# Four weight buffers with loads two experts ahead, and a gelu that stays in PSUM, in the mixture-of-experts stage of a small language model tower

## Chip, cores and metric

The kernel runs on one core of one Trainium2 chip. The metric is the device time in microseconds (us) of one execution. The median of three runs before the change is 1504.65 us (1501.33 to 1506.21).

## What is computed

Four sequences of 512 tokens (2048 tokens, 128 features) pass through a token embedding, a causal attention layer, a gated feed-forward layer, a second attention layer, and a mixture of 64 experts. Only the last part is touched by the change:

```python
logits = x @ router_w + router_b
probs = jax.nn.softmax(logits, axis=-1)
top_w, top_idx = jax.lax.top_k(probs, K)            # K = 42 of E = 64
top_w = jax.nn.softmax(top_w, axis=-1)
comb = jnp.zeros((N, E), x.dtype).at[jnp.arange(N)[:, None], top_idx].set(top_w)
h = jax.nn.gelu(jnp.einsum('td,edh->teh', xt, w1) + b1, approximate=False)   # 128 -> 256
y = jnp.einsum('teh,ehd->ted', h, w2) + b2                                   # 256 -> 128
out = jnp.einsum('ted,te->td', y, comb)
```

Every expert is computed for all 2048 tokens; `comb` holds a token's share of each expert, zero where the expert is not chosen.

## The kernel before

There is no scheduler: each engine's instruction stream is written out by hand and the engines meet at semaphores. Features lie on the 128 partitions, tokens along the free dimension. All data are fp32, and each product of matrices is made of three fp32r matmuls (`three`, lines 173 to 175): high part by high part, high by low, low by high.

**The expert stage** handles expert e in four steps, numbered m = 4e + k with k = 0 to 3. A step is one half of the 256 hidden features (k // 2) by 1024 of the 2048 tokens (k % 2). Names that the text uses:

- `rise(m)` on TensorE makes the hidden features of step m: 6 matmuls of 128x512 into a pair of PSUM banks, banks 4 and 5 for even k, 6 and 7 for odd k. It counts up `h_mm`.
- The gelu on ScalarE (line 544) reads the bank pair, adds the bias, writes the SBUF buffer `HG[k]`, and counts up `gelu`.
- `weigh(m)` on VectorE (line 890) multiplies `HG[k]` by the shares `CB` of this expert, in place, and counts up `scaled`.
- `hi_part(m)` on ScalarE (line 529) rounds `HG[k]` to its high part `HHI`; `lo_part(m)` on VectorE (line 886) subtracts that to get the low part `HLO` and counts up `hl`.
- `fall(m)` on TensorE multiplies both parts by the second weight matrix: 6 matmuls of 128x512 that add to banks 0 to 3. It counts up `down`.

TensorE's order is `rise(m)`, `fall(m - 3)`, `rise(m + 1)`, `fall(m - 2)` and so on (LAG = 3), thus 12 matmuls per step and 48 per expert. ScalarE's order is the gelu of m, then `hi_part(m - 1)`; VectorE's is `weigh(m)`, then `lo_part(m - 1)`.

**Weights.** SyncE loads expert e's weights (257 KB, line 230) into `WRAW[e % 2]` once `down` has reached 4e - 5, that is when `fall(4e - 6)` has ended, and right behind it the expert's shares (1 MB, one row of a DRAM table broadcast to 128 partitions, line 233) into `CB[e % 2]`. GpSimd splits the weights into `WHI` and `WLO`, in two halves of two instructions each (lines 321 and 324): the half for `rise`, which counts up `wsplit1`, then the half for `fall`, which counts up `wsplit2`. `rise(4e)` waits for `wsplit1`. Experts 0 and 1 are loaded and split ahead; the loops then take two experts per pass, so that 62 experts go through them.

Of the kernel before, what the change touches and what calls it, by code (L numbers as in the profile page):

```python
# [10 lines left out]
ALU = mybir.AluOpType  # L11
# [15 lines left out]
LAG = 3  # L27
PW = 256
# [12 lines left out]
def vocabulary_tower(nc, tok, consts, rows, cols, emb, vel_w2t, a0, gfc1t, gfc2t, gfc2b, ffn, a1, rw, rb, ew, eb2,  # L41
                     comb_dram, out):
    ctx = ExitStack()
    with ctx:
# [76 lines left out]
        WRAW = [fa(6144 + 514 * i, 514) for i in range(2)]  # L121
# [12 lines left out]
        WHI = [ra(4096 + 1024 * i, 512) for i in range(2)]  # L134
        WLO = [ra(4608 + 1024 * i, 512) for i in range(2)]
# [31 lines left out]
        wld = [sem(f"ld_expert{i}") for i in range(2)]  # L167
# [37 lines left out]
        def _(sp):  # L205
# [30 lines left out]
            weights(1, 1)  # L236

# [6 lines left out]
            def expert(e, i):  # L244


                sp.wait_ge(s["down"], 4 * e - 5)
                weights(e, i)
                sp.wait_ge(s["scaled"], 4 * (e - 1))
                shares(e, i)  # L250

            with sp.Fori(1, E // 2) as pair:
                expert(2 * pair, 0)
                expert(2 * pair + 1, 1)
# [8 lines left out]
        def _(pool):  # L263
# [63 lines left out]
            for e in range(2):  # L327
                pool.wait_ge(wld[e], 16)
                split_weights(e, e, 0)
                split_weights(e, e, 1)  # L330
            with pool.Fori(1, E // 2) as pair:
                for i in range(2):
                    e = 2 * pair + i
# [8 lines left out]
        def _(act):  # L342
# [204 lines left out]
            expert(1, 1)  # L547
            with act.Fori(1, E // 2) as pair:
                expert(2 * pair, 0)
                expert(2 * pair + 1, 1)  # L550
# [4 lines left out]
        def _(dve):  # L555
# [332 lines left out]
            def weigh(m, k, i):  # L888
                dve.wait_ge(s["gelu"], m + 1)
                V.tensor_tensor(HG[k % 4], HG[k % 4], CB[i][:, 1024 * (k % 2):1024 * (k % 2) + 1024], ALU.mult)\  # L890
                    .then_inc(s["scaled"], 1)

            def expert(e, i, first=False):
                for k in range(4):
# [5 lines left out]
                    weigh(m, k, i)  # L900
# [14 lines left out]
        def _(pe):  # L915
# [302 lines left out]
            def expert(e, i):  # L1218
                pe.wait_ge(s["wsplit1"], e + 1)
                for k in range(4):  # L1220
# [3 lines left out]
                    fall(4 * e + k - LAG, (k - LAG) % 4, i if k >= LAG else 1 - i)  # L1224
# [23 lines left out]
            expert(1, 1)  # L1248
# [76 lines left out]
```

## Time and profile before

| | before |
|---|---|
| median of three runs | 1504.65 us (1501.33 to 1506.21) |
| span of the profiled execution | 1506.2 us |
| TensorE, VectorE, ScalarE, GpSimd busy | 93%, 83%, 69%, 40% of the span |
| expert stage | from about 745 us to the end |
| granted TensorE clock, 760 to 1495 us | 1.00 of full speed |

The profiled execution's own time is its span of 1506.2 us, the upper end of the three runs and 1.5 us above their median. PE stands for TensorE's matmuls, PEld for its weight loads, DVE for VectorE, ACT for ScalarE, POOL for GpSimd, SP for SyncE; a small q behind a name is that engine's instruction queue. "Busy" of a matmul overlaps with the next one's, so the pace of TensorE is to be read from start to start.

### The profile page before, as it was taken

How to read it: one execution, taken by the hardware profiler on the slowest of the kernel's cores; microseconds unless marked ns; L12 is line 12 of the kernel's file. 1: busy time of each engine (PE TensorE's matmuls, PEld its weight loads, DVE VectorE, ACT ScalarE, POOL GpSimd, SP SyncE). 2: the span in 40 equal slices, each digit the busy share in tenths (PEclk: the TensorE clock that was granted, in tenths of full speed). 3: DMA queues.
4: the chain of work that ended last, by engine and by line, in shares of the span. 5: the costliest groups of instructions: out<-in, count | busy, mean ns of one | idle time of the engine just before them, and what ended most of it. 6: DMA issues, size and time to landing. Idle time of an engine off the chain costs nothing.

```text
span 1506.2 us, 22069 instructions
## 1 busy us (share of the span) xinstructions
PE 1406.3 (93%) x6710; PEld 1124.5 (75%) x6710; DVE 1254.7 (83%) x1900; ACT 1035.6 (69%) x1688; POOL 605.3 (40%) x501
## 2 busy tenths in 40 slices
PE   5899999878899999998699999999999999999998
PEld 4788888666688888887477777777777777777776
DVE  5688888576588888886899899898999998998988
ACT  5677777554477677775677777777777777777776
POOL 0333333234333433333044455444555444555443
PEclk9899999889699999998799999999999999999999
DMA  6000000000000000000123322223322223323222
GB/s 247 15 2 0 0 0 0 1 17 0 0 1 1 0 0 0 0 0 1 43 105 110 129 109 105 105 105 117 126 105 105 105 105 122 122 105 105 105 106 97
DMA packets 21676, 94.76 MB, mean 63 GB/s; under 512 B 2960, under 2 KB 3472, under 8 KB 13200
## 3 DMA queue, kind: packets, MB, share of 16 engines
q1 hardware_dynamic: 21648, 94.42, 17.3%
q8 instruction: 14, 0.23, 0.1%
q14 instruction: 14, 0.11, 0.0%
HBM read 92.83 MB, written 1.57 MB: 63 GB/s over the span
## 4 chain that ended last, share of the span: by engine, by line
PE 65%; POOL 12%; DMA 12%; DVE 7%; issue 2%; ACT 1%; POOLq 0%; SPq 0%; DVEq 0%; ACTq 0%
PE banks L173 15%; PE banks L174 14%; PE banks L175 14%; DMA arena_f<-in_ew 11%; POOL arena_f32r L324 6%; PE banks L1032 6%; POOL arena_f32r L321 5%; PE banks L1055 4%; PE banks L1057 3%; PE banks L1051 3%; DVE arena_f L785 3%; PE banks L952 1%; PE banks L959 1%; PE banks L967 1%; DVE arena_f L858 1%
## 5 line engine op out<-in xcount | busy, mean ns | idle before, releaser
L890 DVE TENSOR_TENSOR arena_f<-arena_f 128x1024 f32<-128x1024 f32 x256 | 339.3, 1326 | 60.5 <-ACT arena_f L544 56.7
L544 ACT ACTIVATE arena_f<-banks,arena_f 128x1024 f32<-128x1024 f32 x252 | 282.7, 1122 | 128.4 <-PE banks L175 128.3
L886 DVE TENSOR_TENSOR arena_f32r<-arena_f,arena_f32r 128x1024 fp32r<-128x1024 f32 x256 | 349.8, 1366 | 16.2 <-ACT arena_f32r L529 7.2
L173 PE MATMUL banks<-arena_f32r 128*128 128x512 f32 (+3 forms) x860 | 343.2, 399 | 6.5 <-DVE arena_f32r L886 2.7
L321 POOL TENSOR_TENSOR arena_f32r<-arena_f,constants 128x256 fp32r<-128x256 f32 x128 | 177.4, 1386 | 397.7 <-DMA arena_f<-in_ew 397.7
L174 PE MATMUL banks<-arena_f32r 128*128 128x512 f32 (+3 forms) x860 | 330.0, 384 | 0.0
L175 PE MATMUL banks<-arena_f32r 128*128 128x512 f32 (+3 forms) x860 | 326.9, 380 | 0.0
L529 ACT ACTIVATE arena_f32r<-arena_f 128x1024 fp32r<-128x1024 f32 x256 | 271.6, 1061 | 71.1 <-PE banks L175 69.6
L279 POOL TENSOR_TENSOR arena_f<-arena_f,small 128x512 f32<-128x512 f32 (+2 forms) x192 | 175.3, 935 | 329.2 <-DVE small L704 329.1
L173 PE MATMUL banks<-normed_hi,arena_f32r 128*128 128x512 f32 (+1 forms) x598 | 248.3, 415 | 47.2 <-POOL arena_f32r L324 30.1
L175 PE MATMUL banks<-normed_hi,arena_f32r 128*128 128x512 f32 (+1 forms) x598 | 239.8, 401 | 0.0
L174 PE MATMUL banks<-normed_lo,arena_f32r 128*128 128x512 f32 (+1 forms) x598 | 239.5, 400 | 0.0
L692 DVE TENSOR_TENSOR arena_f32r<-banks,arena_f32r 128x512 fp32r<-128x512 f32 (+3 forms) x264 | 152.2, 587 | 69.1 <-ACT arena_f32r L427 68.4
L427 ACT ACTIVATE arena_f32r<-banks 128x512 fp32r<-128x512 f32 (+3 forms) x264 | 131.5, 518 | 103.4 <-PE banks L1032 103.2
L324 POOL TENSOR_TENSOR arena_f32r<-arena_f,arena_f32r 128x256 fp32r<-128x256 f32 x128 | 194.9, 1523 | 10.0
L173 PEld LDWEIGHTS banks<-arena_f32r 128*128 128x128 f32 x860 | 161.8, 188 | 47.5 <-issue 4.6
L173 PEld LDWEIGHTS banks<-normed_hi,arena_f32r 128*128 128x128 f32 x598 | 114.7, 192 | 98.5 <-ACT arena_f L544 56.3
L175 PEld LDWEIGHTS banks<-arena_f32r 128*128 128x128 f32 x860 | 161.8, 188 | 32.2
L174 PEld LDWEIGHTS banks<-arena_f32r 128*128 128x128 f32 x860 | 162.1, 188 | 28.9 <-issue 0.5
L431 ACT ACTIVATE arena_f<-banks,small 128x512 f32<-128x512 f32 (+3 forms) x256 | 154.1, 608 | 0.0
L697 DVE TENSOR_REDUCE small<-banks 128x1 f32<-128x512 f32 (+3 forms) x256 | 146.3, 582 | 2.9 <-PE banks L1057 2.9
L175 PEld LDWEIGHTS banks<-normed_hi,arena_f32r 128*128 128x128 f32 x598 | 114.3, 191 | 27.9
(178 smaller groups left out, 1725.5 us busy)
## 6 DMA issues: line engine op xcount, KB each, us to landing
arena_f<-comb SPq DMA_DIRECT2D x63, 1024.0 KB, 4.8
arena_f<-in_ew SPq DMA_DIRECT2D x64, 257.0 KB, 2.7
arena_f<-in_ffn SPq DMA_DIRECT2D x1, 4630.5 KB, 21.7
arena_f<-in_a SPq DMA_DIRECT2D x1, 2048.0 KB, 10.8
arena_f<-in_tok SPq DMA_DIRECT2D x1, 1024.0 KB, 4.7
arena_f<-in_a SPq DMA_DIRECT2D x1, 1024.0 KB, 7.6
out<-residual SPq DMA_DIRECT2D x2, 512.0 KB, 2.7
comb<-arena_f SPq DMA_DIRECT2D x1, 512.0 KB, 4.2
```

What stands on the lines that cost most here:

```text
L173: pe.matmul(o, w_hi, x_hi, start=start, stop=False, **kw)
L174: pe.matmul(o, w_hi, x_lo, start=False, stop=False, **kw)
L175: return pe.matmul(o, w_lo, x_hi, start=False, stop=stop, **kw)
L279: nc.gpsimd.tensor_tensor(PB[i][:, c, 0:w[c]], PB[i][:, c, 0:w[c]], RDEN[:, 4 * i + c:4 * i + c + 1].to_broadcast([128, w[c]]), ALU.mult). ...
L321: nc.gpsimd.tensor_tensor(WHI[i][:, c], WRAW[i][:, c], ONE.to_broadcast([128, 256]), ALU.mult)\
L324: nc.gpsimd.tensor_tensor(WLO[i][:, c], WRAW[i][:, c], WHI[i][:, c].bitcast(F32), ALU.subtract)\
L431: A(PB[i][:, c, 0:w[c]], bank(SBANK[c])[:, 0:w[c]], ACT.Exp, bias=NMAX[:, 4 * i + c:4 * i + c + 1], accum_out=DEN[:, 4 * i + c:4 * i + c + ...
L529: A(HHI[k % 2], HG[k % 4], ACT.Copy).then_inc(s["hh"], 1)
L544: g = A(HG[k % 4], bank(4 + 2 * (k % 2), 2), ACT.Gelu, bias=WRAW[i][:, 512 + k // 2:513 + k // 2])
L692: V.tensor_tensor(PTLO[j % 2][:, lo[j]:512], bank(3 + j % 2)[:, lo[j]:512], PTHI[j % 2][:, lo[j]:512].bitcast(F32), ALU.subtract).then_inc ...
L886: V.tensor_tensor(HLO[k % 2], HG[k % 4], HHI[k % 2].bitcast(F32), ALU.subtract).then_inc(s["hl"], 1)
L890: V.tensor_tensor(HG[k % 4], HG[k % 4], CB[i][:, 1024 * (k % 2):1024 * (k % 2) + 1024], ALU.mult)\
```

## The change

Weights get four buffers instead of two, raw and split, and each engine's loop takes four experts per pass. SyncE loads expert e + 2 when it handles expert e, and its wait is now for `down` at 4e - 4 (`fall(4e - 5)` has ended) where it was 4e - 5; the shares of expert e are issued right behind, as before. GpSimd splits four experts ahead of the loops, and in them both halves of an expert wait for its load and for the buffer's previous user only. The gelu is written back to the PSUM bank pair from which it was read, and `weigh` reads it there and writes `HG[k]`. So the bank pair is free for `rise(m + 2)` when `scaled` has counted step m, where it was free at `gelu`. The gelu waits no more for `HG[k]` to be free.

```diff
+NW = 4
-        WRAW = [fa(6144 + 514 * i, 514) for i in range(2)]
+        WRAW = [fa(6144 + 514 * i, 514) for i in range(NW)]
-        WHI = [ra(4096 + 1024 * i, 512) for i in range(2)]
-        WLO = [ra(4608 + 1024 * i, 512) for i in range(2)]
+        WHI = [ra(4096 + 1024 * i, 512) for i in range(NW)]
+        WLO = [ra(4608 + 1024 * i, 512) for i in range(NW)]
...
             weights(0, 0)
             weights(1, 1)
+            sp.wait_ge(s["res0"], B)
+            weights(2, 2)
+            weights(3, 3)
...
-            def expert(e, i):
-                sp.wait_ge(s["down"], 4 * e - 5)
-                weights(e, i)
-                sp.wait_ge(s["scaled"], 4 * (e - 1))
-                shares(e, i)
+            def ahead(e, j):
+                sp.wait_ge(s["down"], 4 * e - 4)
+                weights(e + 2, j)
+                sp.wait_ge(s["scaled"], 4 * e - 4)
+                shares(e, j % 2)
...
-            with sp.Fori(1, E // 2) as pair:
-                expert(2 * pair, 0)
-                expert(2 * pair + 1, 1)
+            with sp.Fori(0, E // 4 - 1) as four:
+                for j in range(4):
+                    ahead(4 * four + 2 + j, j)
+            for e in (E - 2, E - 1):
+                sp.wait_ge(s["scaled"], 4 * e - 4)
+                shares(e, e % 2)
...
-            for e in range(2):
+            for e in range(NW):
                 pool.wait_ge(wld[e], 16)
                 split_weights(e, e, 0)
                 split_weights(e, e, 1)
...
-                    pool.wait_ge(wld[i], 8 * (e - i) + 16)
-                    pool.wait_ge(s["h_mm"], 4 * e - 4)
+                    pool.wait_ge(wld[i], 4 * (e - i) + 16)
+                    pool.wait_ge(s["down"], 4 * e - 12)
                     split_weights(e, i, 0)
-                    pool.wait_ge(s["down"], 4 * e - 4)
                     split_weights(e, i, 1)
...
                     act.wait_ge(s["h_mm"], m + 1)
-                    act.wait_ge(s["hl"], m - 3)
-                    g = A(HG[k % 4], bank(4 + 2 * (k % 2), 2), ACT.Gelu, bias=WRAW[i][:, 512 + k // 2:513 + k // 2])
-                    g.then_inc(s["gelu"], 1)
+                    rise = bank(4 + 2 * (k % 2), 2)
+                    A(rise, rise, ACT.Gelu, bias=WRAW[i][:, 512 + k // 2:513 + k // 2]).then_inc(s["gelu"], 1)
...
                 dve.wait_ge(s["gelu"], m + 1)
-                V.tensor_tensor(HG[k % 4], HG[k % 4], CB[i][:, 1024 * (k % 2):1024 * (k % 2) + 1024], ALU.mult)\
+                g = HG[k % 4] if first else bank(4 + 2 * (k % 2), 2)
+                V.tensor_tensor(HG[k % 4], g, CB[i][:, 1024 * (k % 2):1024 * (k % 2) + 1024], ALU.mult)\
                     .then_inc(s["scaled"], 1)
...
-                if not isinstance(m, int) or m >= 2:
+                if not isinstance(m, int) or m >= 6:
+                    pe.wait_ge(s["scaled"], m - 1)
+                elif m >= 2:
                     pe.wait_ge(s["gelu"], m - 1)
```

On TensorE, at the start of an expert in the loop, the instructions before the change are these (`normed_hi` and `normed_lo` are the stage's input, `arena_f32r` holds split weights and the hidden parts; the first six matmuls are a `rise`, what follows the wait for `hl` is a `fall`):

```order
L1200 ISA [waits wsplit1]
L173 MATMUL banks<-normed_hi,arena_f32r 128x512 [waits gelu]
L174 MATMUL banks<-normed_lo,arena_f32r 128x512
L175 MATMUL banks<-normed_hi,arena_f32r 128x512
L173 MATMUL banks<-normed_hi,arena_f32r 128x512
L174 MATMUL banks<-normed_lo,arena_f32r 128x512
L175 MATMUL banks<-normed_hi,arena_f32r 128x512
L1209 REGISTER_ALU
L173 MATMUL banks<-arena_f32r 128x512 [waits hl]
```

At the same place TensorE has, after the change:

```order
L1206 ISA [waits wsplit1]
L174 MATMUL banks<-normed_hi,arena_f32r 128x512 [waits scaled]
L175 MATMUL banks<-normed_lo,arena_f32r 128x512
L176 MATMUL banks<-normed_hi,arena_f32r 128x512
L174 MATMUL banks<-normed_hi,arena_f32r 128x512
L175 MATMUL banks<-normed_lo,arena_f32r 128x512
L176 MATMUL banks<-normed_hi,arena_f32r 128x512
L1217 REGISTER_ALU
L174 MATMUL banks<-arena_f32r 128x512 [waits hl]
```

No matmul moved: the first matmul of a `rise` waits for the multiply where it waited for the gelu, and the wait for the weights stands where it stood.

On GpSimd, the four split instructions of one expert in the loop, before (`arena_f` is the raw buffer, `arena_f32r` the split one, `pair` the wait of the second instruction for the first):

```order
L335 ISA [waits ld_expert0]
L321 TENSOR_TENSOR arena_f32r<-arena_f,constants 128x256 [waits h_mm]
L323 ISA
L324 TENSOR_TENSOR arena_f32r<-arena_f,arena_f32r 128x256 [waits pair]
L321 TENSOR_TENSOR arena_f32r<-arena_f,constants 128x256 [waits down]
L323 REGISTER_ALU
L324 TENSOR_TENSOR arena_f32r<-arena_f,arena_f32r 128x256 [waits pair]
```

And after:

```order
L341 ISA [waits ld_expert2]
L327 TENSOR_TENSOR arena_f32r<-arena_f,constants 128x256 [waits down]
L329 ISA
L330 TENSOR_TENSOR arena_f32r<-arena_f,arena_f32r 128x256 [waits pair]
L327 TENSOR_TENSOR arena_f32r<-arena_f,constants 128x256
L329 REGISTER_ALU
L330 TENSOR_TENSOR arena_f32r<-arena_f,arena_f32r 128x256 [waits pair]
```

The four instructions are the same; the wait between the two halves is gone, and the one ahead of the first half is for a `fall` of the expert four back.

## Rows read from the trace of the kernel before

**Rows 1.** The page's part 1: busy time, share of the span and instructions.

```profile
PE 1406.3 (93%) x6710; PEld 1124.5 (75%) x6710; DVE 1254.7 (83%) x1900; ACT 1035.6 (69%) x1688; POOL 605.3 (40%) x501
```

**Rows 2.** Busy time in 760 to 1495 us: length, engines (instructions), PEclk, DMA share, GB/s.

```profile
760.00:1495.00 735.00, 704.88 (x2974) 552.31 (x2974) 663.52 (x497) 540.55 (x497) 362.38 (x247) 1.00 0.30 109
```

**Rows 3.** Waits in 760 to 1495 us: total us, times, longest.

```profile
POOL arena_f32r L321 <- DMA arena_f<-in_ew: 355.8, 61, 6.5
...
PE banks L173 <- POOL arena_f32r L324: 30.1, 62, 0.6
```

**Rows 4.** SP's queue in order of time: start us, us, what (weights L230, shares L233).

```profile
755.08 0.36 SPq L230 DMA_DIRECT2D arena_f<-in_ew  x1
...
1111.14 0.33 SPq L230 DMA_DIRECT2D arena_f<-in_ew  x1
1111.75 0.33 SPq L233 DMA_DIRECT2D arena_f<-comb  x1
...
1479.04 0.33 SPq L230 DMA_DIRECT2D arena_f<-in_ew  x1
```

**Rows 5.** The page's part 6: DMA issues, KB each, median us to landing.

```profile
arena_f<-comb SPq DMA_DIRECT2D x63, 1024.0 KB, 4.8
arena_f<-in_ew SPq DMA_DIRECT2D x64, 257.0 KB, 2.7
```

**Rows 6.** PE in order of time over one expert, 1105 to 1118 us.

```profile
1105.48 0.39 PE L174 MATMUL banks<-normed_lo,arena_f32r 128*128 128x512 f32 x1
...
1109.19 0.39 PE L175 MATMUL banks<-normed_hi,arena_f32r 128*128 128x512 f32 x1
...
1113.59 0.39 PE L173 MATMUL banks<-normed_hi,arena_f32r 128*128 128x512 f32 x1
...
1116.14 0.39 PE L175 MATMUL banks<-arena_f32r 128*128 128x512 f32 x1
...
1117.06 0.49 PE L173 MATMUL banks<-normed_hi,arena_f32r 128*128 128x512 f32 x1 [0.53 <-POOL arena_f32r L324]
...
1117.39 0.39 PE L174 MATMUL banks<-normed_lo,arena_f32r 128*128 128x512 f32 x1
```

**Rows 7.** POOL in order of time: the second split instruction of that expert.

```profile
1115.34 1.59 POOL L324 TENSOR_TENSOR arena_f32r<-arena_f,arena_f32r 128x256 fp32r<-128x256 f32 x1
```

**Rows 8.** ACT in order of time: the gelu behind the rise that ended near 1109 us.

```profile
1109.63 1.12 ACT L544 ACTIVATE arena_f<-banks,arena_f 128x1024 f32<-128x1024 f32 x1 [0.34 <-PE banks L175]
```

**Rows 9.** DVE in order of time: two multiplies and a low part.

```profile
1110.78 1.23 DVE L890 TENSOR_TENSOR arena_f<-arena_f 128x1024 f32<-128x1024 f32 x1 [0.24 <-ACT arena_f L544]
...
1114.94 1.40 DVE L886 TENSOR_TENSOR arena_f32r<-arena_f,arena_f32r 128x1024 fp32r<-128x1024 f32 x1
...
1119.99 1.25 DVE L890 TENSOR_TENSOR arena_f<-arena_f 128x1024 f32<-128x1024 f32 x1 [0.43 <-ACT arena_f L544]
```

**Rows 10.** Groups by form in 760 to 1495 us: busy us, mean ns, idle before.

```profile
L886 DVE TENSOR_TENSOR arena_f32r<-arena_f,arena_f32r 128x1024 fp32r<-128x1024 f32 x249 | 341.2, 1370 | 15.9 <-ACT arena_f32r L529 7.0
L890 DVE TENSOR_TENSOR arena_f<-arena_f 128x1024 f32<-128x1024 f32 x248 | 329.6, 1329 | 55.7 <-ACT arena_f L544 55.6
L544 ACT ACTIVATE arena_f<-banks,arena_f 128x1024 f32<-128x1024 f32 x249 | 279.3, 1122 | 128.1 <-PE banks L175 128.1
L529 ACT ACTIVATE arena_f32r<-arena_f 128x1024 fp32r<-128x1024 f32 x248 | 263.1, 1061 | 66.7 <-PE banks L175 66.7
```

**Rows 11.** DVE and POOL in order of time, second attention layer: multiply-like instruction reading PSUM.

```profile
569.92 1.04 POOL L279 TENSOR_TENSOR arena_f<-arena_f,small 128x512 f32<-128x512 f32 x1 [0.41 <-DVE small L704]
570.16 0.69 DVE L692 TENSOR_TENSOR arena_f32r<-banks,arena_f32r 128x512 fp32r<-128x512 f32 x1 [0.32 <-ACT arena_f32r L427]
```

**Rows 12.** POOL's last split ahead of the loops, DVE around it, in order of time.

```profile
715.49 0.64 POOL L324 TENSOR_TENSOR arena_f32r<-arena_f,arena_f32r 128x256 fp32r<-128x256 f32 x1
...
714.97 0.58 DVE L838 TENSOR_SCALAR arena_f<-arena_f 128x256 f32<-128x256 f32 x1
...
716.96 0.29 DVE L838 TENSOR_SCALAR arena_f<-arena_f 128x256 f32<-128x256 f32 x1
```

More of the change, by code:

```diff
@@ L166, in vocabulary_tower @@
         s = {k: sem(k) for k in names}
-        wld = [sem(f"ld_expert{i}") for i in range(2)]
+        wld = [sem(f"ld_expert{i}") for i in range(NW)]
         cbd = [sem(f"ld_comb{i}") for i in range(2)]
@@ L330, in _ @@
                 split_weights(e, e, 1)
-            with pool.Fori(1, E // 2) as pair:
-                for i in range(2):
-                    e = 2 * pair + i
-                    pool.wait_ge(wld[i], 8 * (e - i) + 16)
-                    pool.wait_ge(s["h_mm"], 4 * e - 4)
+            with pool.Fori(1, E // NW) as four:
+                for i in range(NW):
+                    e = NW * four + i
+                    pool.wait_ge(wld[i], 4 * (e - i) + 16)
+                    pool.wait_ge(s["down"], 4 * e - 12)
                     split_weights(e, i, 0)
-                    pool.wait_ge(s["down"], 4 * e - 4)
                     split_weights(e, i, 1)
@@ L542, in expert @@
                     act.wait_ge(s["h_mm"], m + 1)
-                    act.wait_ge(s["hl"], m - 3)
-                    g = A(HG[k % 4], bank(4 + 2 * (k % 2), 2), ACT.Gelu, bias=WRAW[i][:, 512 + k // 2:513 + k // 2])
-                    g.then_inc(s["gelu"], 1)
+                    rise = bank(4 + 2 * (k % 2), 2)
+                    A(rise, rise, ACT.Gelu, bias=WRAW[i][:, 512 + k // 2:513 + k // 2]).then_inc(s["gelu"], 1)
                     hi_part(m - 1, k + 3)
[L547 to L550, printed above, removed]
+            for e in range(1, NW):
+                expert(e, e)
+            with act.Fori(1, E // NW) as four:
+                for i in range(NW):
+                    expert(NW * four + i, i)
             hi_part(4 * E - 1, 3)
@@ L886, in lo_part, with weigh @@
                 V.tensor_tensor(HLO[k % 2], HG[k % 4], HHI[k % 2].bitcast(F32), ALU.subtract).then_inc(s["hl"], 1)
-            def weigh(m, k, i):
+            def weigh(m, k, i, first):
                 dve.wait_ge(s["gelu"], m + 1)
-                V.tensor_tensor(HG[k % 4], HG[k % 4], CB[i][:, 1024 * (k % 2):1024 * (k % 2) + 1024], ALU.mult)\
+                g = HG[k % 4] if first else bank(4 + 2 * (k % 2), 2)
+                V.tensor_tensor(HG[k % 4], g, CB[i][:, 1024 * (k % 2):1024 * (k % 2) + 1024], ALU.mult)\
                     .then_inc(s["scaled"], 1)
@@ L899, in expert @@
                         dve.wait_ge(cbd[i], 8 * (e + i))
-                    weigh(m, k, i)
+                    weigh(m, k, i, first)
                     if not (first and k == 0):
@@ L1223, in expert @@
                     rise(4 * e + k, k, i)
-                    fall(4 * e + k - LAG, (k - LAG) % 4, i if k >= LAG else 1 - i)
+                    fall(4 * e + k - LAG, (k - LAG) % 4, i if k >= LAG else (i - 1) % NW)
             pe.wait_ge(s["x_lo"], 4 * NC)
@@ L1247, in _ @@
             pe.wait_ge(s["comb_b"], NC)
-            expert(1, 1)
-            with pe.Fori(1, E // 2) as pair:
-                expert(2 * pair, 0)
-                expert(2 * pair + 1, 1)
+            for e in range(1, NW):
+                expert(e, e)
+            with pe.Fori(1, E // NW) as four:
+                for i in range(NW):
+                    expert(NW * four + i, i)
             for m in range(4 * E - LAG, 4 * E):
-                fall(m, m % 4, 1, last=m >= 4 * E - 2)
+                fall(m, m % 4, NW - 1, last=m >= 4 * E - 2)
 def kernel(**inputs):
```

## The prediction

> **What bounds the kernel now.** I read the page's busy shares first: TensorE is busy for 93% of the span and VectorE for 83% [rows 1], which says where to look, not what waits for what. Then the busy times of the expert stage alone, 760 to 1495 us: TensorE 704.9 of 735 us at a granted clock of 1.00 (the 2.4 GHz level), VectorE 663.5, ScalarE 540.6, GpSimd 362.4 [rows 2]. TensorE is the fullest, and not full. The waits of the same stretch name what is missing: 62 times, once per expert of the loops, the first matmul of an expert waits for GpSimd's second split instruction, and GpSimd's first one has itself waited 355.8 us in total for the weights to land [rows 3]. So the loop runs SyncE, DMA, GpSimd, TensorE, SyncE.
>
> One expert in order of time shows the size. From 1105.48 (second matmul of the expert) to 1116.14 (its last, the 48th) TensorE starts 46 further matmuls in 10.66 us, 0.2317 us each and with no hole [rows 6]; 48 of them are 11.12 us. Then the next one starts at 1117.06 instead of 1116.37, and the one after it at 1117.39 instead of 1117.29: a hole of 0.79 us. It ends 0.13 us after GpSimd's instruction of 1115.34 to 1116.93 [rows 7]. The mean over all passes comes from SyncE: the first load of the loops is issued at 755.08 and the 62nd at 1479.04 [rows 4], thus 723.96 / 61 = 11.868 us per expert. The hole is on average 11.868 - 11.124 = 0.744 us, and 62 of them are 46.1 us. Within an expert nothing else holds TensorE, so this is all that can be had without fewer matmuls.
>
> **Loads and splits two experts ahead.** The load of expert e + 2 is now issued in the third step of expert e - 1, that is 2.5 experts or 28 us ahead of its `rise`. Landing takes 2.7 us [rows 5], and even four split instructions at the 1.59 us of [rows 7] add 6.4: ready some 19 us early. The wait ahead of the split (`down` of the expert four back) is met by then, since the same count released the load. Term: -46.1 us.
>
> **Shares come later.** SyncE's wait is one `fall` further on, and the shares stand behind it in the queue. In the trace they are issued at 1111.75 [rows 4], land 4.8 us later at 1116.55 [rows 5], and the first multiply that reads them starts at 1119.99 [rows 9]: 3.44 us to spare. The new issue is one step later, 12 x 0.2317 = 2.78 us, and the expert begins up to 0.79 us earlier. What is left is -0.13 us at such a boundary: the first multiply of an expert waits about 0.1 us for its shares. Behind it on VectorE stands `lo_part` of the step before. Does TensorE notice? Take the step whose `rise` starts its last matmul at 1109.19 [rows 6]: gelu from 1109.63 to 1110.75 [rows 8], multiply from 1110.78 to 1112.01 [rows 9]. TensorE needs the bank pair for the `rise` whose first matmul starts at 1113.59 [rows 6], its weights loaded one matmul earlier, at 1113.36. So the new wait for `scaled` has 1.35 us of slack. `fall` of that step needs the low part, made from 1114.94 to 1116.34 [rows 9] while GpSimd was active; without the hole its weights would be loaded at 1116.37 + 5 x 0.2317 = 1117.53, slack 1.2 us. A delay of 0.1 us is covered by both; if that cover were gone it would cost 62 x 0.1 = 6 us. Term: 0.
>
> **The gelu in PSUM.** No row shows ScalarE writing PSUM. The gelu lasts 1.122 us and `hi_part` 1.061, together 2.18 of a step of 2.78 [rows 10], so the gelu may grow by 0.6 us before ScalarE is the slowest engine, and shrinking it gains nothing. The nearest rows, both 128x1024 on ScalarE, bound it at 1.06 and 1.12; for the worst case I let reading and writing one bank take turns, which would double the instruction to about 2.2. I take 1.12. Term: 0.
>
> **The multiply from PSUM.** It is a two-input instruction with one input in PSUM. The nearest row is the attention layer's 128x512 form, 0.69 us while GpSimd worked all through it [rows 11]; twice that is 1.38 us, an upper end with the fixed part counted twice, at which VectorE would need 4 x 1.38 + 4 x 1.37 = 11.0 us per expert. The SBUF form takes 1.23 us with GpSimd idle [rows 9] and 1.329 on average [rows 10]. I take 1.23, since the PSUM row shows no slowing. VectorE's load per expert is then 4 x 1.23 + 4 x 1.37 = 10.4 us (today 4 x 1.329 + 4 x 1.370 = 10.8), below the 11.12 of TensorE. The average difference hides what matters: VectorE's slow spells were the two steps in which GpSimd split weights.
>
> On that spell the Trainium skill has a rule ("SBUF — State Buffer", section Who interferes with whom): a VectorE instruction with at most one SBUF input does not contend with GpSimd, one with two does. The trace agrees on the first half by the 0.69 us row. With the rule VectorE needs 10.4 us per expert, without it 10.8; both leave TensorE the bound, so by either the sum is the same.
>
> **Start and end.** GpSimd splits two more experts ahead of the loops. They follow the split that ends at 716.1 us [rows 12], so some 5 us more run beside VectorE's routing work. A routing instruction beside a split took 0.58 us, alone 0.29 [rows 12]; one such and little else of that kind is left by then, for what follows reads one SBUF tensor. I take +0.4 us, with 0 and +1.5 as the ends. SyncE's new wait for `res0` is met before the second attention layer begins, and what is queued behind it (the shares' DRAM table) waits for a later event anyway: 0. The tail behind the last expert is unchanged.
>
> **The sum.** 1506.2 - 46.1 + 0.4 = 1460.5 us for an execution like the profiled one. The median of the runs is 1.5 us below that execution, so I predict 1459 us, 3.0% less.
>
> **The rivals.**
>
> *VectorE becomes the bound* (7%). For it: it is the second fullest engine, has 0.3 us per expert to spare over today's load, and gets a new wait for shares. If the multiply gained nothing from GpSimd and cost x more for PSUM, its load would be 10.8 + 4x; with x = 0.15 and the 0.1 us wait that is 11.5 us per expert, (11.868 - 11.5) x 62 = 23 us kept, 1483 us. It decides from x = 0.06 on, where load and wait reach 11.12. Against it: 0.69 us in [rows 11]. The Trainium skill speaks for it ("Perfetto Trace Analysis", section Optimizing Scalar/DVE Operations): the fixed part of a VectorE instruction is about 60 ns on SBUF and about 125 on PSUM. By those figures x would be 0.065, an estimate, and only together with unrelieved contention would VectorE come level with TensorE.
>
> *The shares or another wait take the hole's place* (5%). The shares have lost all their spare time, and each further microsecond of landing is one at the start of every expert, as SyncE's issue hangs on TensorE. But it is felt only beyond 1.35 us: a landing of 4.8 + 1.2 = 6.0 us. At 6.8 us the whole gain would be gone, 1505 us; at 6.4 it is half, 1482. Against it: the 63 landings have a median of 4.8 and the weights travel ahead of them today too.
>
> *The gelu in place is slow, and the kernel slower than before* (5%). The place is ScalarE; the gelu doubles to 2.2 us, with `hi_part` 3.26 us per step or 13.0 per expert, 1506.2 + 62 x (13.0 - 11.87) = 1578 us. It decides on the sign from 2.97 - 1.06 = 1.91 us per gelu, and eats some of the gain from 1.72. Against it: nothing in the trace has ScalarE slower for where its data lie (1.122 from PSUM, 1.061 from SBUF). I give 3% to the slower side and 2% to a lesser loss, near 1475.
>
> *The change does not do what it says* (1%), or the matmuls lose pace as TensorE has no rest any more and PSUM more traffic (2%). The granted clock is 1.00 through 11 us without a hole, so I see no sign of it; a clock of 0.94 would bring the time back to 1506.
>
> **How the numbers follow.** The forecast has 80%, with its own range of 1455 to 1466: the span of the three runs before is 5 us, and the start may cost 1 more. A measurement of this kernel can tell about 0.3%, 4.5 us, from no change. Faster: 80 + 7 + 4 (shares, most cases) + 2 (gelu) + 1 = 94%. The same: 2%. Slower: 4% (gelu 3, the rest 1). The range must reach into the partial cases a little: 1454 to 1470.
>
> **What would show it.** The first matmul of an expert has no wait for GpSimd and loads are issued 11.12 us apart. GpSimd waits for landings as before, off TensorE's path. TensorE is busy all through the expert stage. VectorE's multiply reads `banks` in about 1.23 us and shows a small wait for the shares' DMA once per expert; the low parts keep their slow spells. The gelu stays near 1.1 us. The prediction is wrong if TensorE waits for `scaled` or `hl`, if loads come more than 11.3 us apart, or if the routing stage grows by more than 1.5 us.

## The result, and the profile after

| | before | after |
|---|---|---|
| median of six runs | 1506.84 us (1501.33 to 1511.51) | 1458.43 us (1455.94 to 1469.09) |
| ratio after / before | | 0.9693, 95% interval 0.9659 to 0.9728 |
| span of the profiled execution | 1506.2 us | 1467.3 us |

The change makes the kernel 3.1% faster by the ratio, which is taken over all twelve runs; 1459 us was predicted. The profiled execution of the changed kernel is its slowest of six (1469.09 us), which has a reason outside the change and is taken apart below. The time of a run is 1.8 to 1.9 us above its span in all six runs after, so times are compared with times below, and spans with spans.

The page's part 1 (busy time, share, instructions) and, of part 4, the chain that ended last by engine; the last line is that chain in the kernel before:

```profile
PE 1396.9 (95%) x6710; PEld 1135.8 (77%) x6710; DVE 1212.3 (83%) x1900; ACT 1028.0 (70%) x1688; POOL 460.4 (31%) x501
...
PE 89%; DVE 8%; ACT 1%; DMA 1%; issue 1%; POOL 0%; DVEq 0%; SPq 0%; ACTq 0%
```

```profile
PE 65%; POOL 12%; DMA 12%; DVE 7%; issue 2%; ACT 1%; POOLq 0%; SPq 0%; DVEq 0%; ACTq 0%
```

GpSimd and the loads, 12% each before, have all but gone from that chain, and GpSimd is busy for 145 us less than in [rows 1] with the same 501 instructions. The expert stage in one window, answering to [rows 2]:

```profile
760.00:1455.00 695.00, 694.53 (x2999) 561.56 (x2998) 625.17 (x500) 536.95 (x501) 213.29 (x240) 1.00 0.31 116
```

TensorE is busy for 694.5 of 695 us; before it was 704.9 of 735. VectorE has 70 us of idle time. SyncE's queue gives the pace (weights are line 231 now, shares line 234):

```profile
764.62 0.36 SPq L231 DMA_DIRECT2D arena_f<-in_ew  x1
...
786.86 0.33 SPq L231 DMA_DIRECT2D arena_f<-in_ew  x1
787.37 1.16 SPq L234 DMA_DIRECT2D arena_f<-comb  x1
...
1009.99 0.33 SPq L231 DMA_DIRECT2D arena_f<-in_ew  x1
1010.50 0.33 SPq L234 DMA_DIRECT2D arena_f<-comb  x1
...
1421.43 0.33 SPq L231 DMA_DIRECT2D arena_f<-in_ew  x1
```

From the first load of the loops to the 60th: (1421.43 - 764.62) / 59 = 11.13 us per expert, where [rows 4] gave 11.868. The waits in 760 to 1460 us (total us, times, longest), answering to [rows 3]:

```profile
POOL arena_f32r L327 <- DMA arena_f<-in_ew: 449.8, 56, 41.4
...
DVE arena_f L896 <- DMA arena_f<-comb: 7.0, 15, 2.3
...
PE banks L174 <- DVE arena_f L896: 0.5, 1, 0.5
```

The 62 waits of TensorE for GpSimd are gone, and GpSimd's own wait for landings has grown to 449.8 us: it is done early, and nobody waits for it (41.4 us of that wait are one, behind the four experts that were split ahead). What is new are 15 waits of VectorE for the shares, 7.0 us in all, and one of TensorE behind them. The groups by form in 800 to 1400 us (busy us, mean ns, idle before), answering to [rows 10]:

```profile
L891 DVE TENSOR_TENSOR arena_f32r<-arena_f,arena_f32r 128x1024 fp32r<-128x1024 f32 x216 | 281.4, 1303 | 27.0 <-ACT arena_f32r L534 20.1
L896 DVE TENSOR_TENSOR arena_f<-banks,arena_f 128x1024 f32<-128x1024 f32 x216 | 264.5, 1225 | 31.5 <-ACT banks L549 17.5 <-DMA arena_f<-comb 4.3
L549 ACT ACTIVATE banks<-banks,arena_f 128x1024 f32<-128x1024 f32 x216 | 235.3, 1089 | 66.4 <-PE banks L176 66.4
...
L327 POOL TENSOR_TENSOR arena_f32r<-arena_f,constants 128x256 fp32r<-128x256 f32 x108 | 118.5, 1097 | 400.5 <-DMA arena_f<-in_ew 378.7 <-PE banks L176 21.8
L330 POOL TENSOR_TENSOR arena_f32r<-arena_f,arena_f32r 128x256 fp32r<-128x256 f32 x108 | 75.7, 701 | 8.5
```

The multiply takes 1.225 us from PSUM (1.329 from SBUF before), the low parts 1.303 (1.370), the gelu 1.089 (1.122). GpSimd's two kinds of split instruction take 1.10 and 0.70 us; in the same 600 us of the kernel before they took 1.41 and 1.55.

**Where the 38.9 us between the two profiled executions come from.** The first instruction of the routing stage is the same in both traces, and nothing that the change adds on VectorE or TensorE lies ahead of it; before, then after:

```profile
708.28 0.39 DVE L833 TENSOR_TENSOR arena_f<-banks,arena_f 128x256 f32<-128x256 f32 x1
```

```profile
712.90 0.39 DVE L838 TENSOR_TENSOR arena_f<-banks,arena_f 128x256 f32<-128x256 f32 x1
```

Up to there the execution after is 4.62 us longer; from there to the end it is 754.4 us against 797.9, thus 43.5 shorter, and 4.6 - 43.5 is the difference of 38.9. The 4.6 us lie in stages whose matmuls did not change, and they go with the granted clock. The window of 300 to 420 us (PEclk is the third number from the end) in the kernel before, in the one after, and in an experiment below (`four_buffers_only`) whose streams ahead of the experts are those of after:

```profile
300.00:420.00 120.00, 98.36 (x396) 76.08 (x397) 83.55 (x118) 59.17 (x129) 45.20 (x36) 0.81 0.02 6
```

```profile
300.00:420.00 120.00, 97.43 (x380) 76.07 (x380) 80.53 (x116) 58.11 (x131) 45.75 (x35) 0.77 0.03 10
```

```profile
300.00:420.00 120.00, 99.54 (x431) 76.73 (x430) 88.09 (x122) 63.67 (x139) 46.57 (x37) 0.87 0.03 10
```

More matmuls get done in the same 120 us the higher the clock: 380, 396 and 431 at 0.77, 0.81 and 0.87. The experiment reached the same routing instruction at 702.17 us, earlier than both. The six runs of after say the same: mean granted clocks of 0.960 and 0.961 go with 1469.09 and 1464.97 us, 0.967 to 0.971 with 1455.94 to 1459.09. That the clock is the cause is read from these figures; no run set it by itself. So the median of the runs is the measure of the change, and a pair of traces is compared from the routing stage on.

### The profile page after: what moved, and what is told of

It reads as the page before. It is cut to its first block, busy times and chain, and to the rows that moved or that the text cites. A ratio compares the mean times of both kernels' runs of the same rounds, so it can differ in the third digit from the quotient of the medians.

```text
span 1467.3 us, 21612 instructions
## 1 busy us (share of the span) xinstructions
PE 1396.9 (95%) x6710; PEld 1135.8 (77%) x6710; DVE 1212.3 (83%) x1900; ACT 1028.0 (70%) x1688; POOL 460.4 (31%) x501
## 4 chain that ended last, share of the span: by engine, by line
PE 89%; DVE 8%; ACT 1%; DMA 1%; issue 1%; POOL 0%; DVEq 0%; SPq 0%; ACTq 0%
PE banks L174 22%; PE banks L175 22%; PE banks L176 22%; PE banks L1038 6%; PE banks L1061 4%; PE banks L1063 3%; PE banks L1057 3%; DVE arena_f L790 3%; PE banks L958 1%; PE banks L965 1%; PE banks L973 1%; DVE arena_f L863 1%; PE banks L1059 1%; DMA arena_f<-comb 0%; PE banks L997 0%
## 5 line engine op out<-in xcount | busy, mean ns | idle before, releaser
L891 DVE TENSOR_TENSOR arena_f32r<-arena_f,arena_f32r 128x1024 fp32r<-128x1024 f32 x256 | 332.1, 1297 | 32.2 <-ACT arena_f32r L534 24.1
L896 DVE TENSOR_TENSOR arena_f<-banks,arena_f 128x1024 f32<-128x1024 f32 x252 | 308.6, 1225 | 39.6 <-ACT banks L549 20.8
L549 ACT ACTIVATE banks<-banks,arena_f 128x1024 f32<-128x1024 f32 x252 | 274.5, 1089 | 77.2 <-PE banks L176 77.1
L327 POOL TENSOR_TENSOR arena_f32r<-arena_f,constants 128x256 fp32r<-128x256 f32 x128 | 136.2, 1064 | 479.0 <-DMA arena_f<-in_ew 449.8
L174 PE MATMUL banks<-normed_hi,arena_f32r 128*128 128x512 f32 (+1 forms) x598 | 243.7, 408 | 18.4 <-DVE arena_f32r L809 10.4
L175 PEld LDWEIGHTS banks<-normed_lo,arena_f32r 128*128 128x128 f32 x598 | 115.4, 193 | 24.7
```

Source lines behind the costliest of these rows:

```text
L174: pe.matmul(o, w_hi, x_hi, start=start, stop=False, **kw)
L175: pe.matmul(o, w_hi, x_lo, start=False, stop=False, **kw)
L327: nc.gpsimd.tensor_tensor(WHI[i][:, c], WRAW[i][:, c], ONE.to_broadcast([128, 256]), ALU.mult)\
L549: A(rise, rise, ACT.Gelu, bias=WRAW[i][:, 512 + k // 2:513 + k // 2]).then_inc(s["gelu"], 1)
L891: V.tensor_tensor(HLO[k % 2], HG[k % 4], HHI[k % 2].bitcast(F32), ALU.subtract).then_inc(s["hl"], 1)
L896: V.tensor_tensor(HG[k % 4], g, CB[i][:, 1024 * (k % 2):1024 * (k % 2) + 1024], ALU.mult)\
```

## The experiments

The theory carried into them: the whole gain is the hole of 0.744 us per expert, and what remains is TensorE at 48 x 0.2317 = 11.12 us. The rivals: part of the gain is the relief of VectorE by PSUM, not the load two experts ahead; and the shares' later wait has no slack, so that a little more would undo the gain. All ratios are to the kernel before on the same chip: a median of 1506.23 us (13 runs) for the first four kernels, 1507.41 (7 runs) for the last four.

**four_buffers_only: the buffers and early loads alone.** The changed kernel, with the gelu and the multiply as they were before.

```diff
-                    rise = bank(4 + 2 * (k % 2), 2)
-                    A(rise, rise, ACT.Gelu, bias=WRAW[i][:, 512 + k // 2:513 + k // 2]).then_inc(s["gelu"], 1)
+                    act.wait_ge(s["hl"], m - 3)
+                    g = A(HG[k % 4], bank(4 + 2 * (k % 2), 2), ACT.Gelu, bias=WRAW[i][:, 512 + k // 2:513 + k // 2])
+                    g.then_inc(s["gelu"], 1)
...
-                g = HG[k % 4] if first else bank(4 + 2 * (k % 2), 2)
-                V.tensor_tensor(HG[k % 4], g, CB[i][:, 1024 * (k % 2):1024 * (k % 2) + 1024], ALU.mult)\
+                V.tensor_tensor(HG[k % 4], HG[k % 4], CB[i][:, 1024 * (k % 2):1024 * (k % 2) + 1024], ALU.mult)\
...
-                if not isinstance(m, int) or m >= 6:
-                    pe.wait_ge(s["scaled"], m - 1)
-                elif m >= 2:
+                if not isinstance(m, int) or m >= 2:
                     pe.wait_ge(s["gelu"], m - 1)
```

> The changed kernel with its four buffers and early loads, but with the gelu written to SBUF and multiplied there, as before. Theory (the gain is the weights' early arrival alone): no wait of TensorE for GpSimd, 11.12 us per expert, a ratio of 0.969 to the kernel before, about 1459 us; GpSimd's split instructions stay at 1.4 to 1.5 us and VectorE at 10.8 us per expert. Rival (VectorE needs the relief that the multiply from PSUM gives): VectorE falls behind in the steps beside the splits, TensorE waits for hl or gelu, over 11.2 us per expert and over 1466 us.

Measured: 1463.01 us median of four runs (1453.99 to 1468.64), ratio 0.972 (0.9656 to 0.9785). The window of its expert stage, and VectorE's groups by form in 800 to 1400 us:

```profile
765.00:1440.00 675.00, 675.00 (x2915) 545.75 (x2914) 642.72 (x487) 529.34 (x487) 341.14 (x237) 1.00 0.32 118
```

```profile
L896 DVE TENSOR_TENSOR arena_f<-arena_f 128x1024 f32<-128x1024 f32 x216 | 299.2, 1385 | 18.5 <-DMA arena_f<-comb 11.7 <-ACT arena_f L549 5.3
L892 DVE TENSOR_TENSOR arena_f32r<-arena_f,arena_f32r 128x1024 fp32r<-128x1024 f32 x217 | 295.8, 1363 | 8.2 <-ACT arena_f32r L534 8.1
```

TensorE has no hole at all, at 11.12 us per expert. The two VectorE instructions of a step take 1.385 + 1.363 = 2.75 us of its 2.78 (queued ones overlap a little in the records, and the engine is busy for 642.7 of 675 us): nearly full, and yet not the bound. It waits for the shares 41 times, 14.4 us in all, and TensorE does not notice. The rival, over 11.2 us per expert without the relief of VectorE, is refuted; the median lies between the two forecasts (1459 and over 1466), and the pace decides.

**psum_gelu_only: the gelu in PSUM alone.** The kernel before, two buffers, its late load and its old waits, with the three edits of the diff above turned round. If the early load is what makes the gain, this one gains nothing.

> The kernel before with two buffers and its old loads, but with the gelu kept in PSUM and multiplied from there. Theory A (only the moment at which an expert's first weights are split counts): in the changed kernel's trace split instructions beside a multiply take 0.6 to 0.8 us and beside a low part up to 1.77, against 1.30 and 1.59 before, so the first two end 0.6 to 1.6 us earlier and the hole of 0.74 us shrinks to 0 to 0.2 us: 1460 to 1473 us. Theory B (the two buffers must go for any gain): the hole stays, 1500 to 1507 us.

Measured: 1463.32 us (1462.29 to 1464.23, four runs), ratio 0.9721 (0.9676 to 0.9766). The other half of the change, without the first, gives the whole gain too. The load is as late as before; this is what follows it in the trace, on SyncE, GpSimd and TensorE:

```profile
1113.37 0.33 SPq L230 DMA_DIRECT2D arena_f<-in_ew  x1
...
1116.30 0.61 POOL L321 TENSOR_TENSOR arena_f32r<-arena_f,constants 128x256 fp32r<-128x256 f32 x1 [7.55 <-DMA arena_f<-in_ew]
1116.99 0.74 POOL L324 TENSOR_TENSOR arena_f32r<-arena_f,arena_f32r 128x256 fp32r<-128x256 f32 x1
...
1118.61 0.39 PE L173 MATMUL banks<-normed_hi,arena_f32r 128*128 128x512 f32 x1
```

The pair of splits that `rise` needs ends at 1117.73, 4.36 us behind the issue and 0.88 us ahead of TensorE's matmul at 1118.61. In the kernel before the load is issued at 1111.14 [rows 4] and the pair ends at 1116.93 [rows 7], 5.79 us behind it. The way from the issue to the split weights has shrunk by 1.43 us, nearly twice the hole, and all of it is GpSimd's: the landing takes as long as before (2.93 us from the issue to GpSimd's start, 2.82 before), the pair 1.43 us instead of 2.97. Theory A of the expectation holds: beside the multiply that reads only one operand from SBUF, GpSimd runs at 0.6 to 0.74 us per instruction, where the same pair in the kernel before took 1.30 and 1.59:

```profile
1113.96 1.30 POOL L321 TENSOR_TENSOR arena_f32r<-arena_f,constants 128x256 fp32r<-128x256 f32 x1 [5.80 <-DMA arena_f<-in_ew]
```

VectorE at that time, in `psum_gelu_only`:

```profile
1115.77 1.22 DVE L890 TENSOR_TENSOR arena_f<-banks,arena_f 128x1024 f32<-128x1024 f32 x1 [0.20 <-ACT banks L544]
...
1117.18 1.63 DVE L885 TENSOR_TENSOR arena_f32r<-arena_f,arena_f32r 128x1024 fp32r<-128x1024 f32 x1 [0.19 <-ACT arena_f32r L529]
```

GpSimd's instruction of 1116.30 stands beside the multiply, and both take their short time (0.61 and 1.22). The low part at 1117.18 reads two operands from SBUF, and it takes 1.63 us. Over the loop this kernel takes 11.13 us per expert (62 loads from 756.96 to 1435.86 us).

**early_load: two buffers, the same slow splits, and a load that comes earlier.** The kernel before, where SyncE waits only for `scaled` (the multiply of the last step of expert e - 2, whose gelu was the last to read the buffer), and not for `down`. The added wait for `wsplit2` keeps the loop's first load from a buffer that is still to be split.

```diff
             def expert(e, i):
-                sp.wait_ge(s["down"], 4 * e - 5)
-                weights(e, i)
                 sp.wait_ge(s["scaled"], 4 * (e - 1))
+                weights(e, i)
                 shares(e, i)
...
+            sp.wait_ge(s["wsplit2"], 1)
```

> The kernel before with two buffers and the gelu in SBUF; SyncE issues weights and shares of expert e when the multiplies of expert e - 2 are done, instead of waiting for a fall one and a half steps later. The issue comes some 4.9 us earlier (1106.1 instead of 1111.1 in the trace of before), the hole is 0.74. Theory A (only the arrival counts): no hole, 11.12 us per expert, ratio 0.969, about 1459 us. Rival (four buffers are needed, as GpSimd's second half holds the queue or VectorE falls behind): a hole of 0.2 us or more remains, over 1471 us.

Measured: 1461.89 us (1457.38 to 1462.88, four runs), ratio 0.9708 (0.9659 to 0.9756). Again 11.12 us per expert and no hole:

```profile
765.00:1440.00 675.00, 675.00 (x2915) 546.01 (x2914) 652.47 (x486) 529.11 (x487) 342.66 (x244) 1.00 0.32 117
```

GpSimd is as busy as in `four_buffers_only` (342.7 us of 675 against 341.1), and its two kinds of split take 1.26 and 1.55 us, so that they are still slow: the lead of the load did it. The load of an expert is now issued 9.2 us ahead of the expert's first matmul, where `psum_gelu_only`, with the old wait and no hole, has 5.2: 3.9 us earlier, or 1.4 steps. Neither more buffers nor PSUM is needed for the 46 us. **two_buffers_all** puts the edits of these two together (two buffers, early load, gelu in PSUM).

> The kernel before with two buffers, loads and shares issued when the multiplies of expert e - 2 are done, and the gelu kept in PSUM: the two small edits of the earlier runs together. Theory (TensorE's 48 matmuls of 0.2317 us are the floor, any of the edits reaches it): 11.12 us per expert, and the routing stage is 0.45 us shorter than with four splits ahead, 1457 to 1460 us. Rival (edits add up): under 1450 us.

Measured: 1462.86 us (1456.87 to 1466.52, four runs), ratio 0.9706 (0.9647 to 0.9765), TensorE again without a hole at 11.1 us per expert. It is the same time with half of the weight buffers.

**shares_later: one step of the shares' slack taken away.** The changed kernel, with SyncE's wait ahead of the shares one step further on.

```diff
-                sp.wait_ge(s["scaled"], 4 * e - 4)
+                sp.wait_ge(s["down"], 4 * e - 3)
                 shares(e, j % 2)
```

> The changed kernel with the shares of expert e issued one step (2.78 us) later. The first multiply of an expert then waits about 2.9 us for them. Theory (the new wait of TensorE for the multiply has 1.35 to 1.6 us of slack, and what goes beyond it stands on the path once per expert): 1.3 to 1.6 us more per expert, 1540 to 1555 us. Rival 1 (VectorE catches up, nothing shows): 1459 us. Rival 2 (no slack, the whole wait counts): 1458 + 62 x 2.9 = 1638 us.

Measured: 1514.91 us (1510.92 to 1525.54, ten runs), ratio 1.0076 (1.0049 to 1.0103): the whole gain is gone. Against the kernel before it is 0.8% slower, which is outside the interval but too little to count as more than the same time. The theory said 1540 to 1555 us, and both rivals (1459 and 1638) are further off. The waits in 765 to 1440 us, and one expert on SyncE, VectorE, ScalarE and TensorE:

```profile
DVE arena_f L896 <- DMA arena_f<-comb: 124.6, 56, 2.5
...
PEld banks L174 <- DVE arena_f L896: 62.6, 56, 1.3
...
PE banks L174 <- DVE arena_f L896: 38.7, 56, 0.9
```

```profile
1005.79 0.33 SPq L231 DMA_DIRECT2D arena_f<-in_ew  x1
1008.56 0.33 SPq L234 DMA_DIRECT2D arena_f<-comb  x1
...
1009.57 1.52 DVE L891 TENSOR_TENSOR arena_f32r<-arena_f,arena_f32r 128x1024 fp32r<-128x1024 f32 x1 [0.19 <-ACT arena_f32r L534]
1009.82 1.09 ACT L549 ACTIVATE banks<-banks,arena_f 128x1024 f32<-128x1024 f32 x1 [0.28 <-PE banks L176]
...
1013.37 1.22 DVE L896 TENSOR_TENSOR arena_f<-banks,arena_f 128x1024 f32<-128x1024 f32 x1 [2.28 <-DMA arena_f<-comb]
...
1014.65 0.50 PE L174 MATMUL banks<-normed_hi,arena_f32r 128*128 128x512 f32 x1 [0.71 <-DVE arena_f L896]
```

The multiply starts with the landing of the shares, at 1013.37, 4.8 us behind their issue as in [rows 5]; every first multiply of an expert waits for them, 124.6 / 56 = 2.2 us, and the rise that needs its bank pair waits for the multiply. An expert takes 12.08 us over the loop, 0.96 more than 11.12.

The wait was forecast at 2.9 us and came out at 2.2, for a reason that stands in the two queues. In the changed kernel the shares are issued 0.51 us behind the weights of the same pass (1009.99 and 1010.50 above), here 2.77 us behind them (1005.79 and 1008.56). So the edit moved their issue by 2.26 us and not by a step of 2.78. Counted from the end of the gelu (1009.82 + 1.09 = 1010.91) the multiply comes 2.46 us later, and VectorE's low part, slow beside GpSimd, covers the first 0.2 of them. Undelayed, a multiply starts 0.03 us behind its gelu (1110.75 and 1110.78 in the kernel before), so the delay is 2.43 us and costs TensorE 0.96: the slack of the wait for `scaled` is 1.47 us, where the prediction worked out 1.35 by the same reading.

**shares_first: the slack given back.** The changed kernel, with shares issued ahead of the weights and by their own wait alone.

```diff
             def ahead(e, j):
-                sp.wait_ge(s["down"], 4 * e - 4)
-                weights(e + 2, j)
                 sp.wait_ge(s["scaled"], 4 * e - 4)
                 shares(e, j % 2)
+                sp.wait_ge(s["down"], 4 * e - 4)
+                weights(e + 2, j)
```

> The changed kernel with SyncE's two waits and loads in the other order: the shares of expert e as soon as the multiplies of expert e - 2 are done, then the wait for the fall and the weights of expert e + 2. The shares are then issued some 7 us earlier. Theory (the late shares are covered by slack, but for one landing that was 2.3 us late and cost TensorE 0.74 us): VectorE waits for no shares, no hole in the loops, 11.12 us per expert, 1455 to 1460 us, not to be told from the changed kernel. Rival (the waits for shares cost something all along): 0.1 us per expert, 6 us less than the changed kernel.

Measured: 1462.06 us (1453.53 to 1468.21, four runs), ratio 0.9696 (0.9624 to 0.9768). No wait for shares is left and no hole (11.11 us per expert), and the time can't be told from that of the changed kernel, though it lies 2 us above the 1455 to 1460 that were expected: the change left the shares late, and it costs nothing.

**fewer_psum and fewer_sbuf: what PSUM is worth when TensorE is not the bound.** Both leave out the third matmul of each `fall` (the weights' low part by the hidden features' high part), so that an expert has 40 matmuls, 9.3 us. Both issue shares first and have four buffers; the first has the gelu in PSUM, the second the edits of `four_buffers_only`.

```diff
-                    ins = three(pe, bank(c), WHI[i][:, f], WLO[i][:, f], HHI[k % 2][:, h], HLO[k % 2][:, h], False, last,
-                                skip_group_check=True)
+                    pe.matmul(bank(c), WHI[i][:, f], HHI[k % 2][:, h], start=False, stop=False, skip_group_check=True)
+                    ins = pe.matmul(bank(c), WHI[i][:, f], HLO[k % 2][:, h], start=False, stop=last, skip_group_check=True)
```

> The kernel with the shares issued first, and with the third matmul of each fall left out (low part of the second weight matrix by the high part of the hidden features), so that TensorE has 40 instead of 48 matmuls per expert, 9.27 us. It shows what bounds next with the multiply from PSUM. Theory (VectorE is next): durations 4 x 1.225 + 4 x 1.30 = 10.1 us, back to back about 0.09 less each, so 9.4 to 10.1 us per expert and 1350 to 1395 us. Rival (the chain rise, gelu, multiply, rise, or ScalarE at 8.6 us bounds): over 10.3 us.

> The same with 40 matmuls per expert (the third matmul of each fall left out), but with the gelu written to SBUF and multiplied there. Theory (the PSUM part relieves VectorE, hidden as long as TensorE is the bound): durations 4 x 1.384 + 4 x 1.363 = 11.0 us, back to back 10.3 to 11.0 us per expert, 1407 to 1450 us, 40 to 55 us more than with PSUM. Rival (the PSUM part is worth nothing on VectorE): within 5 us of the PSUM form.

Measured: 1347.87 us (1340.24 to 1354.00, four runs), ratio 0.8955 (0.8889 to 0.902), and 1442.61 us (1431.75 to 1446.78, four runs), ratio 0.9561 (0.9492 to 0.9629). Window of 800 to 1300 us and VectorE's groups, of `fewer_psum` and then of `fewer_sbuf`:

```profile
800.00:1300.00 500.00, 500.00 (x2145) 397.25 (x2144) 500.00 (x430) 442.26 (x430) 189.27 (x214) 1.00 0.41 140
...
L891 DVE TENSOR_TENSOR arena_f32r<-arena_f,arena_f32r 128x1024 fp32r<-128x1024 f32 x215 | 274.0, 1275 | 0.0
L896 DVE TENSOR_TENSOR arena_f<-banks,arena_f 128x1024 f32<-128x1024 f32 x215 | 260.1, 1210 | 0.0
```

```profile
800.00:1300.00 500.00, 450.96 (x1837) 335.85 (x1835) 500.00 (x368) 392.10 (x367) 248.34 (x184) 1.00 0.35 120
...
L892 DVE TENSOR_TENSOR arena_f32r<-arena_f,arena_f32r 128x1024 fp32r<-128x1024 f32 x184 | 268.3, 1458 | 0.0
L896 DVE TENSOR_TENSOR arena_f<-arena_f 128x1024 f32<-128x1024 f32 x184 | 261.5, 1421 | 0.0
```

With the multiply from PSUM, 500 us hold 2145 matmuls, 40 x 500 / 2145 = 9.32 us per expert. TensorE's own floor would be 40 x 0.2317 = 9.27, and VectorE is busy for 500 of 500 us, so that both are at their limit there. With the multiply from SBUF they hold 1837, 10.9 us per expert, and VectorE bounds it. PSUM is worth 1.6 us per expert there, 95 us in the medians, and nothing in the kernel with 48 matmuls, where `four_buffers_only` and the changed kernel have the same pace. Of the forecasts that of the SBUF form held; that of the PSUM form was a little too high (9.4 to 10.1 us per expert, 1350 to 1395 us), and so the difference was forecast at 40 to 55 us, about half of what it is. The four durations were taken from the kernels with 48 matmuls; here VectorE's instructions are slower than that in the SBUF form (1.458 and 1.421 us, where 1.363 and 1.384 were taken) and shorter in the PSUM form (1.275 and 1.210 for 1.30 and 1.225).

## Why the prediction was right, point by point

- **The number, 1459 us.** The term of 46 us was right, and the last 0.6 us are luck. The sum is the median of three runs less 45.7 us; from the median of six runs before it would have been 1461.1, and the six runs after lie between 1455.94 and 1469.09. By its interval the ratio stands for a gain of 41 to 51 us. The prediction also took the span of 1506.2 us for the time of the slowest of three runs (1506.21). With 1.8 us between time and span, as after the change, that can't be the same execution; the slip drops out of the sum, since the difference to the median was taken off again.
- **The hole, -46.1 us.** Right. TensorE's pace in the loops is the 0.2317 us predicted, with no hole but one, and every kernel above that removes the hole has the same 11.12 us per expert. (The lead was given as 28 us; it is 9 steps, 24.7 us in the trace, which changes nothing.) The one hole is where SyncE's DMA instruction for the shares took 1.16 us on its queue (787.37, in the queue's rows above) and they landed 6.71 us behind its start, where the median is 4.7. The longer instruction is 0.83 of these 2 us; what held up the rest is open. What followed on VectorE and TensorE:

```profile
794.20 1.23 DVE L896 TENSOR_TENSOR arena_f<-banks,arena_f 128x1024 f32<-128x1024 f32 x1 [2.33 <-DMA arena_f<-comb]
...
794.62 0.39 PE L176 MATMUL banks<-arena_f32r 128*128 128x512 f32 x1
...
795.48 0.50 PE L174 MATMUL banks<-normed_hi,arena_f32r 128*128 128x512 f32 x1 [0.47 <-DVE arena_f L896]
795.82 0.39 PE L175 MATMUL banks<-normed_lo,arena_f32r 128*128 128x512 f32 x1
```

  From 794.62 to 795.82 are 1.20 us instead of 2 x 0.2317: 0.74 lost. From the end of its gelu (791.98) the multiply was delayed by 2.19 us more than the usual 0.03, a slack of 1.45 us. The rival on the shares had it so: felt from a landing of 6.0 us on, the whole hole back at 6.8.
- **The start, +0.4 us.** Right within its range: from the routing instruction above to the first `fall` (matmuls at 747.73 before, 752.94 after) it grew by 0.59 us. Part of it is the instruction that was named, beside the two added splits; [rows 12] have it at 0.58 and 0.29 us, and now it takes

```profile
721.64 0.70 DVE L843 TENSOR_SCALAR arena_f<-arena_f 128x256 f32<-128x256 f32 x1
```

- **A term that was not there.** In the profiled execution the first matmuls of the expert stage ran at about half pace; windows of 10 us from the first `fall` on, before and after:

```profile
747.70:757.70 10.00, 9.97 (x43) 8.16 (x44) 9.09 (x9) 7.59 (x7) 0.00 (x0) 1.00 0.38 142
```

```profile
752.90:762.90 10.00, 9.96 (x37) 8.04 (x38) 8.26 (x8) 6.64 (x6) 0.00 (x0) 0.83 0.21 87
```

  From 753.98 to 757.35 us eight matmuls start 0.42 us apart, 1.5 us lost at a granted clock that was still on the lower level, 1.2 GHz; in the 23 us before them TensorE had been busy for 10.6 (3.08 of the 10 us from 730, 7.55 of the 12.9 from 740). It does not come with the change: `shares_first`, `four_buffers_only` and `early_load` show it, `shares_later`, `psum_gelu_only` and `two_buffers_all` do not. With it the account closes: -46.1 + 0.6 + 1.5 + 0.7 = -43.3, measured -43.5 from the routing stage on.
- **Shares later, 0.** The sum was right, the mechanism only in part. A wait of 0.1 us at each expert was forecast; there are 15 waits, and at most experts none that shows, since the multiply is queued behind a low part that GpSimd slows. At 1010.50 the shares are issued (above), so that they land near 1015.2, and VectorE is busy until then:

```profile
1013.77 1.66 DVE L891 TENSOR_TENSOR arena_f32r<-arena_f,arena_f32r 128x1024 fp32r<-128x1024 f32 x1 [0.19 <-ACT arena_f32r L534]
1015.36 1.22 DVE L896 TENSOR_TENSOR arena_f<-banks,arena_f 128x1024 f32<-128x1024 f32 x1
```

  `shares_first` shows that the lateness costs nothing, `shares_later` how near the edge is: 2.26 us more, and the whole gain is gone. The rival had its place and its size right: 1.35 us of slack said, 1.45 and 1.47 measured. It was likelier than the median of the landings let it seem. Landings of 5.5 to 7.2 us stand once to three times in seven of the ten traces, one of 6.93 us in the kernel before, where 3.4 us to spare covered it. And the slack is the change's own: in `four_buffers_only`, where a rise waits for the gelu only, landings of 6.2 and 6.4 us left no hole in TensorE's work.
- **The gelu in PSUM, 0.** Taken at 1.12 us, measured 1.089, 33 ns less than with an SBUF destination (1.122), and far from the 2.2 us that it would take if reading and writing one bank took turns. The Trainium skill ("ScalarE: Activation LUTs", section Step-by-step: what each stage is for) has a PSUM destination as the quicker one; the 33 ns agree.
- **The multiply from PSUM.** Taken at 1.23, measured 1.225; VectorE's load is 4 x (1.225 + 1.303) = 10.1 us per expert, 10.4 was said, as the low parts got shorter too (1.303 us, where 1.37 was taken): beside the faster splits fewer of them are slowed. Of the rules of the Trainium skill that were weighed, that of "SBUF — State Buffer", section Who interferes with whom, agrees with the trace: the multiply stays at 1.22 beside GpSimd. The larger fixed part on PSUM, from "Perfetto Trace Analysis", section Optimizing Scalar/DVE Operations, is not seen: 1.225 us from PSUM, and 1.23 from SBUF with GpSimd idle [rows 9].
- **What the prediction did not see.** It gave the gelu and the multiply the term 0 and the whole gain to the load two experts ahead. Beside the early load the PSUM part does bring nothing (`four_buffers_only`), but beside the PSUM part the early load brings nothing either (`psum_gelu_only`); by itself each has the full 46 us. That the number came out right does not depend on which of them it was put down to. The prediction looked at what the multiply from PSUM does to VectorE's time alone, and kept GpSimd's splits at 1.59 us. But the relief works in both directions: GpSimd's pair of splits was on the path, and its relief of 1.43 us was nearly twice what was missing. So the hole was closed twice over, and the second closing brought nothing.

## What to carry to other kernels

When a hole is smaller than the work in the chain that makes it, ask what the least edit is that shifts any link: here a load issued 1.4 steps earlier, with two buffers, gave what four buffers and a PSUM detour gave. Two remedies for one hole don't add, so test each alone before both are kept. A relief that is hidden under the bounding engine today (95 us here, as soon as TensorE had 40 matmuls instead of 48) is worth noting for the day when the bound moves, and so is slack that was spent without a cost on the median, as the shares' 3.4 us, after which one late landing cost TensorE 0.74 us.

## What the runs showed of the hardware

- GpSimd and VectorE slow each other, and on either side it depends on VectorE's operands. A 128x256 split takes 0.61 to 0.75 us beside a VectorE instruction with one operand in PSUM, and mostly 1.3 to 1.6 beside one with two in SBUF. The 128x1024 VectorE instruction with two operands in SBUF goes from 1.22 to 1.4 to 1.76 us; with one in PSUM it stays at 1.21 to 1.23 in the loops of every trace that has it. Sometimes one side bears it all, as here in the changed kernel:

```profile
790.70 1.77 POOL L330 TENSOR_TENSOR arena_f32r<-arena_f,arena_f32r 128x256 fp32r<-128x256 f32 x1
...
790.64 1.23 DVE L891 TENSOR_TENSOR arena_f32r<-arena_f,arena_f32r 128x1024 fp32r<-128x1024 f32 x1 [0.19 <-ACT arena_f32r L534]
```

- A VectorE instruction of 128x1024 costs the same from PSUM as from SBUF (1.225 and 1.23 us), and ScalarE's gelu may be written over its own input in PSUM (1.089 us).
- The clock that TensorE is granted in the attention stages differs from one execution to the next (0.77 to 0.87 in the same 120 us of three traces), and the six runs of the changed kernel lie 13 us apart, the two longest at the lowest mean clock; in the expert stage, from 765 us on, it is 1.00 in all ten traces.
- The shares' 1 MB lands 4.7 to 4.8 us behind its issue in the median of each kernel with 48 matmuls, and now and then 5.5 to 7.2; one of the 126 DMA instructions of the changed kernel's expert stage took 1.16 us on SyncE's queue instead of 0.33. A buffer without slack shows it at once.
